# Pointwise stage: token image with neighbouring cells adjacent, and the second product rectified by ScalarE

### What is the reference?

```python
# inside layer 3 (reference); c1 has one output channel, w2c is 128x128
def c2(t):
    return jnp.einsum('bhwc,cd->bhwd', t, w2c) + b2
...
z = jnp.concatenate([z_main[:, :H - 2], u[:, H - 1:H] + y[:, H - 2:H - 1], y[:, H - 1:H]], axis=1)
v = relu(c2(z))
p = jnp.concatenate([z[:, :, :1], z[:, :, 1:] + v[:, :, :-1]], axis=2)
r = relu(c2(p))
q_main = r + jnp.roll(p, 1, axis=2)
q = jnp.concatenate([q_main[:, :, :W - 2], r[:, :, W - 1:W] + p[:, :, W - 2:W - 1], p[:, :, W - 1:W]], axis=2)
...
x = x + _L2_conv_ref(_gn(x), ...)                 # the tokens x3
x = x + _L3_conv_ref(_gn(x), ..., 8)              # the depthwise layer reads x3 again as its residual
```

### What does the change do?

The scratch image x3t changes from [band, column of cells, place in the cell, channel] (with one place of padding) to [band, place, column of cells, channel]. A partition of x3n holds one place of four neighbouring cells, so each now goes out as one run of 2 KB instead of four runs of 512 bytes. The reads of x3t follow the new order, with pieces of 512 bytes as before. The second product p_r is rectified in place in PSUM by ScalarE, with its bias, so the bias no longer enters `lift`, the constant that the input's copy carries. VectorE's four operations become two plain additions: one over the 2x31 whole cells of a pair of rows, and one over the four half cells at the edges.

```diff
--- before.py
+++ after.py
@@ -1385,13 +1385,13 @@
     tiles = ROWS // 2
     chunks = tiles
     rows = x2.rearrange("c (r w) -> c r w", w=COLS)
-    tokens = x3t[:, :, 0:128].rearrange("g a p c -> g p a c")
+    tokens = x3t
     with ExitStack() as ctx:
         m = Scope(nc, ctx, "pw")
         w = m.sb("w", [128, CH])
         b2s = m.sb("b2s", [128, 1])
-        vec = m.sb("vec", [128, 5])
-        bias, low, bias2, low2, lift = (vec[:, i:i + 1] for i in range(5))
+        vec = m.sb("vec", [128, 4])
+        bias, low, bias2, lift = (vec[:, i:i + 1] for i in range(4))
         ones = m.sb("ones", [33, 128])
         xs = m.sb("xs", [128, 17, COLS])
         taus = m.sb("taus", [33, 4, 2, COLS])
@@ -1415,6 +1415,7 @@
         planes_stored = [m.sem(f"planes_stored{i}") for i in range(2)]
         z_made, v_mul, p_made, r_mul, lift_made, s_made = (m.sem(n) for n in ("z_made", "v_mul", "p_made", "r_mul", "lift_made", "s_made"))
         x3_made, x3_wrapped, counted, x3_turned = (m.sem(n) for n in ("x3_made", "x3_wrapped", "counted", "x3_turned"))
+        r_cut = m.sem("r_cut")
         tokens_read, plane_read, plane_wrapped = (m.sem(n) for n in ("tokens_read", "plane_read", "plane_wrapped"))
         block = ctx.enter_context(nc.Block())
         steps = range(-3, tiles + 20)
@@ -1424,6 +1425,10 @@
         last_row = planes[ROWS + SHIFT:ROWS + 2 * SHIFT].rearrange("y d c a -> (y d) (c a)")
         body = planes[SHIFT:ROWS + SHIFT].rearrange("(g y) d c a -> g (y d) (c a)", y=BAND)
         part = CH * WIDE // 8
+
+        def both_edges(first, row, across):
+
+            return bass.AP(first.tensor, first.offset, [first.ap[0], [row, 2], [across, 2], [1, SHIFT]])
 
         def token_stores(e):
 
@@ -1557,7 +1562,10 @@
             act.wait_ge(bias_ready, 2)
 
             for t in steps:
-                a, e = t + 2, t - 9
+                a, b, e = t + 2, t - 1, t - 9
+                if 0 <= b < tiles:
+                    act.wait_ge(r_mul, b + 1)
+                    act.activation(p_r[b % 2][:, :, 0:COLS - 1], p_r[b % 2][:, :, 0:COLS - 1], ACT.Relu, bias=bias2).then_inc(r_cut, 1)
                 if 0 <= a < tiles:
                     slot = a % 8
                     act.wait_ge(loaded[slot], a // 8 * 32 + 32)
@@ -1579,7 +1587,7 @@
         def _(dve):
             for i in range(2):
                 dve.memset(p_v[i][:, :, 0:1], LOWEST)
-                done = dve.memset(p_r[i][:, :, COLS - 1:COLS], LOWEST)
+                done = dve.memset(p_r[i][:, :, COLS - 1:COLS], 0.0)
             done.then_inc(cleared, 1)
             dve.wait_ge(bias_made, 1)
             dve.tensor_tensor(bias, b2s[:, :], p_bias[:, 0:1], ALU.add).then_inc(bias_ready, 1)
@@ -1587,10 +1595,8 @@
             dve.wait_ge(bias_ready, 1)
             dve.tensor_tensor(bias2, bias, p_bias[:, 1:2], ALU.add).then_inc(steps_made, 1)
             dve.tensor_scalar(low, bias, -1.0, None, ALU.mult)
-            dve.tensor_tensor(lift, bias, shift, ALU.add).then_inc(steps_made, 1)
-            dve.wait_ge(steps_made, 2)
-            dve.tensor_scalar(low2, bias2, -1.0, None, ALU.mult)
-            dve.tensor_tensor(lift, lift, bias2, ALU.add).then_inc(bias_ready, 1)
+            dve.wait_ge(steps_made, 1)
+            dve.tensor_tensor(lift, bias, shift, ALU.add).then_inc(bias_ready, 1)
             dve.wait_ge(bias_ready, 2)
 
             for t in steps:
@@ -1621,19 +1627,20 @@
                                              in1=p_tau[a % 2][:, :, :], op0=ALU.mult, op1=ALU.add).then_inc(z_made, 1)
                 if 0 <= b < tiles:
                     s, g, y = b % 2, b // 8, b % 8 * 2
-                    dve.wait_ge(r_mul, b + 1)
+                    dve.wait_ge(r_cut, b + 1)
                     dve.wait_ge(s_made, b + 1)
                     if b % 8 == 0 and g >= 2:
                         dve.wait_ge(x3_turned, 8 * (g - 1))
                         dve.wait_ge(counted, 8 * (g - 1))
-                    for i in range(2):
-                        for d, a_at in ((0, 1), (SHIFT, 0)):
-                            cols = slice(SHIFT - d, 2 * SHIFT - d)
-                            x3 = dve.scalar_tensor_tensor(
-                                out=x3b[:, g % 2, a_at:a_at + PX, y + i, d:d + SHIFT],
-                                in0=p_r[s][:, i].rearrange("p (a d) -> p a d", d=PATCH)[:, :, cols], scalar=low2,
-                                in1=s_[:, s, i].rearrange("p (a d) -> p a d", d=PATCH)[:, :, cols], op0=ALU.max, op1=ALU.add)
-                    x3.then_inc(x3_made, 1)
+                    inner = slice(SHIFT, COLS - SHIFT)
+                    dve.tensor_tensor(
+                        x3b[:, g % 2, 1:PX, y:y + 2, :].rearrange("p a y d -> p y a d"),
+                        p_r[s][:, :, inner].rearrange("p y (a d) -> p y a d", d=PATCH),
+                        s_[:, s, :, inner].rearrange("p y (a d) -> p y a d", d=PATCH), ALU.add)
+                    dve.tensor_tensor(
+                        both_edges(x3b[:, g % 2, 0, y, SHIFT:SHIFT + 1], PATCH, PX * BAND * PATCH - SHIFT),
+                        both_edges(p_r[s][:, 0, 0:1], COLS, COLS - SHIFT),
+                        both_edges(s_[:, s, 0, 0:1], COLS, COLS - SHIFT), ALU.add).then_inc(x3_made, 1)
                 if 0 <= e < chunks:
                     g = e // 8
                     dve.wait_ge(x3_made, 8 * g + 8)
@@ -1733,7 +1740,7 @@
 
         def tokens_at(y, n, x, k):
 
-            cell = x3t[y // BAND, x // PATCH, 0:BAND * PATCH].rearrange("(y d) c -> y d c", d=PATCH)
+            cell = x3t[y // BAND, :, x // PATCH].rearrange("(y d) c -> y d c", d=PATCH)
             return cell[y % BAND:y % BAND + n, x % PATCH:x % PATCH + k]
 
         flat = xw[:, :, :, :, :].rearrange("p k r c a -> p k r (c a)")
@@ -1762,7 +1769,7 @@
                 r, x, y = w // 4, w // 2 % 2, w % 2 * 4
                 if w >= 4:
                     sp.wait_ge(added, w - 3)
-                cells = x3t[r // 2, x:x + PX, r % 2 * 64:r % 2 * 64 + 64].rearrange("a (y d) c -> d a y c", d=PATCH)
+                cells = x3t[r // 2, r % 2 * 64:r % 2 * 64 + 64, x:x + PX].rearrange("(y d) a c -> d a y c", d=PATCH)
                 for d in range(4):
                     sp.dma_start(xr[d * PX:(d + 1) * PX, w % 4], cells[(1 - x) * SHIFT + d][:, y:y + 4]).then_inc(r_loaded[w % 4], 16)
 
@@ -2141,7 +2148,7 @@
 
     x1 = scratch("x1", [ROWS, COLS, CH])
     x2 = scratch("x2", [CH, TOKENS])
-    x3t = scratch("x3t", [ROWS // BAND, WIDE, BAND * PATCH + 1, CH])
+    x3t = scratch("x3t", [ROWS // BAND, BAND * PATCH, WIDE, CH])
     planes = scratch("planes", [ROWS + 2 * SHIFT, PATCH, CH, WIDE])
     spec = [scratch(f"spec{a}", [PARTS, ROWS, CH]) for a in range(2)]
     mixed = [scratch(f"mixed{a}", [ROWS, PARTS, CH]) for a in range(2)]
```

### What did one profiled run look like?

One profiled execution on the slowest core, in us unless ns is written; L12 is line 12 of the kernel. 1 busy time (PEld: TensorE's weight loads), 2 busy tenths in 40 slices (PEclk: granted clock), 3 DMA queues, 4 the chain that ended last, 5 costly groups with the idle time before them and its releaser, 6 DMA issues. The chain is left out here.

```text
span 4793.8 us, 108030 instructions
## 1 busy us (share of the span) xinstructions
PE 4411.2 (92%) x36006; PEld 3297.2 (69%) x36006; DVE 3431.3 (72%) x10053; ACT 2804.1 (58%) x6302; POOL 2614.8 (55%) x2043
## 2 busy tenths in 40 slices
PE   5999999999999999777899989999749997999996
PEld 5777777777777777534577766777424445999995
DVE  7888888888888888651566666666429995567666
ACT  0888888888888888402333343333325662666665
POOL 0999999999999999402233322333105551122222
PEclk8999999999999999887999999999869998999997
DMA  7222222222222222597322222222567887999995
GB/s 311 63 77 73 75 74 74 75 74 76 75 75 75 73 75 74 187 381 248 104 71 73 71 84 71 73 71 73 223 220 214 277 278 245 264 292 293 291 291 137
DMA packets 803939, 713.02 MB, mean 149 GB/s; under 512 B 60693, under 2 KB 700948, under 8 KB 794839
## 3 DMA queue, kind: packets, MB, share of 16 engines
q1 hardware_dynamic: 784875, 672.74, 45.8%
q10 hardware_dynamic: 14717, 20.01, 1.2%
q0 software_dynamic: 3808, 13.47, 0.7%
HBM read 506.70 MB, written 199.29 MB: 147 GB/s over the span
## 5 line engine op out<-in xcount | busy, mean ns | idle before, releaser
L309 POOL TENSOR_TENSOR at_bias<-at_tri,at_mask 128x1024 f32<-128x1024 f32 x512 | 1216.0, 2375 | 27.9 <-DMA at_mask<-in_L_conv_mask_bias_dram 12.1
L427 ACT ACTIVATE at_probs<-at_neg_s,at_neg_max 128x256 f32<-128x256 f32 x2048 | 871.4, 505 | 0.7 <-DVE at_neg_max L478 0.7
L478 DVE CUSTOM_DVE_ANT_0 at_neg_s<-at_p_s,at_bias 128x256 f32<-128x256 f32 x2048 | 759.8, 418 | 7.6 <-PE at_p_s L350 2.9
L301 POOL TENSOR_TENSOR at_paired_t<-at_probs_t 128x512 f32<-128x512 f32 x512 | 655.9, 1281 | 9.7 <-ACT at_probs_t L419 5.6
L361 PE MATMUL at_p_t<-all_ident,at_probs 128*128 128x128 f32 x4096 | 628.3, 276 | 0.6 <-DVE at_probs_t L486 0.4
L969 ACT ACTIVATE ml_h<-ml_p_turns,l_b 128x512 f32<-128x512 f32 x384 | 263.8, 687 | 607.2 <-PE ml_p_turns L928 607.2
L361 PEld LDWEIGHTS at_p_t<-all_ident,at_probs 128*128 128x128 f32 x4096 | 476.0, 141 | 131.7 <-issue 104.1
L1070 POOL TENSOR_TENSOR ml_x2t<-ml_z,ml_xb 128x512 f32<-128x512 f32 x128 | 163.7, 1279 | 675.1 <-DVE ml_z L1036 675.1
L937 PEld LDWEIGHTS ml_p<-l_w1s,ml_h 128*128 128x128 f32 x4096 | 471.9, 192 | 52.7 <-issue 52.7
L1990 POOL TENSOR_TENSOR dw_room<-dw_room,all_b_plain 128x512 f32<-128x512 f32 x128 | 176.9, 1382 | 589.1 <-DMA dw_room<-x3t 589.1
L928 PE MATMUL ml_p_turns<-ml_h,l_w 128*128 128x512 f32 x1024 | 485.3, 597 | 2.3 <-DVE ml_h L1002 2.3
(11 more groups left out here) (230 smaller groups left out, 9110.2 us busy)
## 6 DMA issues: line engine op xcount, KB each, us to landing
dw_xw<-planes SPq DMA_DIRECT2D x128, 528.0 KB, 4.7
sp_xs<-x SPq DMA_DIRECT2D x128, 512.0 KB, 9.1
dw_wts<-patch_w SPq DMA_DIRECT2D x128, 512.0 KB, 6.2
planes<-pw_plane SPq DMA_DIRECT2D x128, 264.0 KB, 3.2
in_xs<-in_x_dram SPq DMA_DIRECT2D x32, 1024.0 KB, 7.7
at_xs<-in_x_dram SPq DMA_DIRECT2D x256, 128.0 KB, 2.5
at_kvs<-in_L_conv_kv_x_dram SPq DMA_DIRECT2D x256, 128.0 KB, 2.7
at_mask<-in_L_conv_mask_bias_dram SPq DMA_DIRECT2D x256, 128.0 KB, 3.3
```

The lines of the kernel that those rows point to most:

```text
L301: pool.tensor_tensor(paired_t[:, n % 2, part], probs_t[:, n % 3, part, 0], probs_t[:, n % 3, part, 1], ALU.add).then_inc(paired, 1)
L309: pool.tensor_tensor(bias[:, n % 2, part], tri[:, part], mask[:, n % 4].unsqueeze(1).broadcast_to((128, 4, COLS)), ALU.add).then_inc(maske ...
L427: e = act.activation(probs[:, h, qh, :], neg_s[:, n % 2, h, qh, :], ACT.Exp, bias=neg_max[:, n % 2, i:i + 1], scale=-1.0)
L478: t = dve.tensor_tensor_reduce(neg_s[:, n % 2, h, qh, :], p_s[h][:, qh, :], bias[:, n % 2, i, :], -1.0, 3.0e38, ALU.add, ALU.min, neg_max[ ...
```

### What were the times without the change?

| what | before |
|---|---|
| median of three runs | 4797.06 us |
| lowest and highest | 4793.52, 4877.1 us |
| profiled execution's own time | 4796.05 us |
| its span | 4793.8 us |
| TensorE busy over the span | 4411.2 us (92%) |
| VectorE | 3431.3 us (72%) |
| ScalarE | 2804.1 us (58%) |
| GpSimd | 2614.8 us (55%) |
| first and last start of the addition into x3b | 3602.4 and 3977.4 us |

### What was expected?

The prediction took VectorE, with the once-in-two-steps wait for tau through GpSimd's edge work, to bound the pointwise stage. About 0.27 us less per two steps made about 17 us; it gave 4776 us, range 4754 to 4799.

### Did it help?

The edit hardly moved the run time (-0.35%).

| | before | after |
|---|---|---|
| median | 4797.06 us | 4780.01 us |
| ratio, after to before | | 0.9965, 95% interval 0.9956 to 0.9974 |
| span of the profiled execution | 4793.8 us | 4778.3 us |
| first and last start of VectorE's addition into x3b | 3602.4 and 3977.4 | 3599.5 and 3959.4 |

The change took 17 us off, 0.35%, a small gain but clear of the noise. I had forecast 4776 us.

The account below looks back on a forecast made before the run.

Parts of the forecast that it names:

- VectorE was full but did not set the pace alone: Pointwise stage: VectorE busy all of 100 us; saving 31 us if it alone set the pace, about 17 us expected.
- VectorE would save 0.24 us a step: VectorE's additions, pointwise stage: 1.03 us falls to 0.79 (0.65 plus 0.14), 31 us over 128 steps.
- the wait for tau would hand back part of it: Pointwise stage, once in two steps: z waits for tau, so 5.95 us shrinks by some 0.27 instead of 0.48.
- TensorE's own work needs no term: Pointwise stage: TensorE, busy 97.85 of 100 us, was called close to VectorE; no time was counted for its work.
- the rectification on ScalarE would fit in its free time: Pointwise stage: some 0.6 us of ScalarE's free 1.2 a step, ending perhaps half a microsecond early, chain not lengthened.
- the 2 KB runs were worth nothing: Pointwise stage's stores: they relieve the DMA engines, but no engine waits for them in steady state; counted as nothing.
- the feared way to a slower kernel: Depthwise stage: residual's 512-byte reads at new strides fall behind TensorE's loads, near 4900 us; slower by over 2%: 0.04.

### Why the total was right, and which steps of it were not

The main cause of the 17 us: the new arithmetic shortens VectorE's additions into x3b from 1.04 to 0.67 us a step (medians, start to start), some 47 us over 128 steps. But the pace of two steps is set by a chain over VectorE, GpSimd and TensorE that holds only one addition of the two, so a pair went from 5.95 to 5.58 us, and VectorE waits for tau in the rest of the time. That is 0.37 us in each of 64 pairs, 23.7 us; 8.6 us of it are lost again to ScalarE's waits for its plane buffer, which now reach VectorE. The pointwise stage, from the first addition into x3b to the last, went from 375.0 to 359.9 us, and to 351.3, the full 23.7 us less, when the plane stores were issued one step earlier. The change with its store layout alone took 4796.60 us against 4797.57, no difference; with its arithmetic alone it took 4788.38; with both, 4780.01 against 4797.06.

The total came out near the forecast partly by luck: the addition was priced too dear, which hid some 7 us of gain, and the waits of ScalarE, counted as nothing, cost 8.6 us. The forecast's own terms, 17 us off 4797, make 4780; the 4776 it gave is 4 us below them, with no term for the difference.

- **That VectorE was full but did not set the pace alone, so that the gain would be a part of what it saves.** Right. VectorE was busy for all of a 100 us stretch before, and for 93.09 of 100 after, and 17 us of some 47 came through.
- **That VectorE would save 0.24 us a step.** Too small: it saves 0.37. I had priced plain additions with the distances of scalar_tensor_tensor, 0.12 us fixed and 1.07 ns an element. A plain addition of a quarter has a median of 279 ns where the form with a maximum and a scalar operand has 342. With ScalarE rectifying and VectorE still adding in four quarters, the four took 0.80 us instead of 1.04. So 0.24 us come from the plain form and 0.13 from the merging. The Trainium skill's page "VectorE: DVE Perf Modes", in the section "The TRN2 errata — SBUF-src ops pay a fixed extra latency per instruction", gives an fp32 tensor_tensor addition of N elements (N+151)/0.96 ns. By that, an estimate from the page, 496 elements take 674 ns; the trace agrees within 1%, with a median of 667 ns, though one operand lies in PSUM here.
- **That the wait for tau would hand back part of it, through a chain over GpSimd's edge work (p, edge, second product, tau, z).** Right. The pair was to shrink by 0.27 us of the 0.48 that its two additions save; what it shrinks by is the saving of one addition. It shrank by 0.24 us where the four quarters save 0.24 each step, and by 0.37 where the two plain additions save 0.37. In the kernel before and in the changed one the weight load of the second product starts 0.05 us after GpSimd's copy of p's edge ends. With half of TensorE's transposes left out the pair stayed at 5.58 us, and TensorE waited for the copy instead (10.2 us in 250, against 0.7). With the copy moved ahead of a small addition, which was meant to bring it 0.15 us sooner and brought it 0.02, the pair was 0.02 us shorter.
- **That TensorE's own work needs no term.** It held here, but narrowly. The forecast put TensorE close to full, at 97.85 of 100 us, and gave no time for its work in a pair. With the copy sooner it issued back to back in pairs of 5.56 us, so its own work takes at most that, 0.02 us less than the chain of the changed kernel. How far below it lies stays open.
- **That the rectification on ScalarE would fit in its free time without lengthening the chain.** Wrong in one step of eight. In the steady pair it fits, with less to spare than the half microsecond forecast: it ended at 3800.49 us, and VectorE's addition began at 3800.65. But every eighth step ScalarE waits for the transfer that frees plane's buffer, in the same queue as the rectification; before, VectorE never stood waiting for ScalarE. Now it waited 8.5 us for it, and after the longest wait, in which TensorE stood 2.41 us, the granted clock averaged 0.66 over 10 us, so part of them ran at the 1.2 GHz level and not at 2.4. The Trainium skill's page "TensorE: Matmul & The Clock Gate", in the section "What's actually happening", says that the clock gate is set by how busy the engine has been recently; the trace agrees, as its low stretch follows that idle spell. With the plane stores issued one step earlier the waits for the buffer fell from 16.2 to 0.7 us and the stage from 359.9 to 351.3 us.
- **That the 2 KB runs were worth nothing.** Right alone (ratio 1.0001, and the reads in the new order, the feared way to a slower kernel, cost nothing either), wrong together with the arithmetic, as far as the stage shows. The change with the old layout took 4788.38 us, 8 us more than with the new one, though the intervals touch; its stage was 363.6 us instead of 359.9. The store layout shortens ScalarE's waits for the plane transfers (21.1 to 16.2 us), and these only matter once ScalarE stands between TensorE and VectorE. With the plane stores a step earlier the stage is 351.4 us with the old layout and 351.3 with the new: the effect goes away with the waits. What the rest of the 8 us is, beyond the 3.7 that the stages differ by, stays open; in the profiled executions 2.2 us lie ahead of the stage, where the layout can't act.

### What carries over to other kernels?

An engine with free time is not free to be put on the path: look at what else stands in its queue, above all waits for transfers, since they become waits of everyone behind it. When several engines wait for one another in turn, find the chain that repeats and count how many of the shortened operations lie in it: here one addition of two, so half of VectorE's saving was lost at both sizes tried. A busy share says less: TensorE read 97.85 of 100 us, and yet the pair went from 5.95 to 5.58 us. And see that an edit moved what it was meant to move before its result is read: GpSimd's copy, put ahead of a small addition, came 0.02 us sooner and not 0.15. A layout that does nothing alone can be worth something once another part of the change has used up the slack, so the parts are to be tried together as well as alone.

### What was not expected of the hardware?

- A plain two-operand addition on VectorE costs about 0.06 us less than a scalar_tensor_tensor of the same shape (128x128 fp32: 279 against 342 ns, one operand in PSUM), which on quarters of 128 elements is a fifth of their price.
- An addition of 16 elements that directly follows one of 496 costs 0.09 us from start to start (3801.23 to 3801.32), though its duration reads 0.16 us.
- With the token stores in runs of 2 KB in place of 512 bytes, and nothing else changed, the DMA engines moved the same 277 GB/s between 3700 and 3950 us at a share of 0.83 where it had been 0.89. In the changed kernel they moved 293 GB/s at 0.88.
